# Expert and shared biases folded into other products, and the rows' doubled part copied by ACT

### What is the reference?

```python
scores = softmax(xt @ gate_w + gate_b)
s = scores + bias
...                       # groups and experts chosen: idx, four per token
w_full = zeros.at[rows, idx].add(scores[idx] * 2.5)
up  = silu(einsum('td,edh->teh', xt, Wu) + bu)
gt  = einsum('td,edh->teh', xt, Wg) + bg
act = up * gt * w_full[:, :, None]
y   = einsum('teh,ehd->td', act, Wd) + w_full @ bd
sh  = silu(xt @ sWu + sbu) * (xt @ sWg + sbg)
return x + y + sh @ sWd + sbd
```

### What was edited?

The up and gate biases become two extra rows (high and low part) under the second block's weights in a new tile `wb2`; the matching two rows of the low part `hl_l` are set to one, so that the last product of an up/gate chain adds the bias. For this DVE's split into low parts is done in two instructions, and ACT copies the weight rows into `wb2` (two experts a pair, at first). The down biases of all experts are added once per token, in the shared pairs, by a product of the token's 17 routing weights (`wkeep`, transposed by TensorE, copied by ACT into `wt`) with `bdn`, both in f32. The table making loses its one-hot part, initial rows are sent after the scatters have landed instead of beside them, and the doubled 64 features are copied by ACT instead of GpSimd, straight after the normalization.

```diff
 # tensor: products of a pair
-                    mm(o, hot[j], bug[:, :], start=True, stop=False)
-                    mm(o, high[:, A], w[j](WA_H, WA_L), start=False, stop=False)
-                    mm(o, low[:, A], w[j](WA_H, WA_L), start=False, stop=False)
+                    mm(o, high[:, A], w[j](WA_H, WA_L), start=True, stop=False)
                     mm(o, high[:, A], w[j](WA_L, WB), start=False, stop=False)
                     mm(o, high[:, B], w[j](WB, WD_H), start=False, stop=False)
-                    ins = mm(o, low[:, B], w[j](WB, WD_H), start=False, stop=True)
+                    pe.wait_ge(S["low_ready"], q + 1)
+                    mm(o, low[:, A], w[j](WA_H, WA_L), start=False, stop=False)
+                    pe.wait_ge(S["lowB_ready"], q + 1)
+                    ins = mm(o, low[0:DB + 2, B], w2[j], start=False, stop=True)
...
+                if kind == "shared":
+                    for j in range(2):
+                        ins = tr(AT_[q % 2][0:ES, (2 + j) * P:(3 + j) * P], wkeep[:, g * TPG + 2 * i + j, :])
...
-                    mm(o, hot[j], bdn[:, :], start=True, stop=False)
-                    mm(o, a_h[:, q % 2, c], w[j](WD_H, WD_L), start=False, stop=False)
+                    if shared:
+                        mm(o, wt[:, q % 2, c], bdn[0:ES, :], start=True, stop=False)
+                    mm(o, a_h[:, q % 2, c], w[j](WD_H, WD_L), start=not shared, stop=False)
 # vector: the low parts
-                v.tensor_tensor(hl_l[:, q % 2, :], XT[q % 2][:, :], hl_h[:, q % 2, :].bitcast(F32), ALU.subtract).then_inc(S["low_ready"], 1)
+                if q == 0:
+                    own.link(v.memset(hl_l[DB:DB + 2, :, 2 * P:4 * P].bitcast(F32), 1.0))
+                for part, done in ((np.s_[:, 0:2 * P], "low_ready"), (np.s_[0:DB, 2 * P:4 * P], "lowB_ready")):
+                    rows, cols = part
+                    v.tensor_tensor(hl_l[rows, q % 2, cols], XT[q % 2][rows, cols], hl_h[rows, q % 2, cols].bitcast(F32), ALU.subtract)\
+                     .then_inc(S[done], 1)
 # scalar
+                if SEQUENCE[q][0] == "shared":
+                    copy(wt[:, q % 2, :], AT_[q % 2][0:ES, 2 * P:4 * P], "wt_ready")
...
+            def low_weights(e):
+                copy(wb2[0:DB, e, :], wx[0:DB, e, WB:WB + 2 * HID], "wb_ready")
...
+                    act.wait_ge(S["x2n_act"], 3 * (turn + 1))
+                    act.wait_ge(S["x2n_dve"], 2 * (turn + 1))
+                    buf = rowbuf[turn % 2]
+                    copy(buf[:, :, P + DB:WCOL], buf[:, :, P:P + DB], "dup_ready")
 # gpsimd
-                if s == 8:
-                    buf = rowbuf[turn % 2]
-                    pool.wait_ge(S["x2n_act"], 3 * (turn + 1))
-                    pool.wait_ge(S["x2n_dve"], 2 * (turn + 1))
...
-                    pool.tensor_copy(buf[:, :, P + DB:WCOL], buf[:, :, P:P + DB]).then_inc(S["dup_ready"], 1)
 # sync: initial rows
-                sp.wait_ge(S["table_ready"], 3 * (g + 1))
+                sp.wait_ge(S["table_ready"], 2 * (g + 1))
+                for k in range(2):
+                    sp.wait_ge(S[f"scattered{2 * g + k}"], 16 * TPG * TOPK // 2)
```

### What does the profiler show before the change?

The page is one execution under the profiler, slowest core; times in us unless marked ns, Lnnn a source line. Parts: engine busy times, 40 slices in busy tenths (PEclk is TensorE's granted clock), DMA queues, the critical chain, the costliest instruction groups (busy, mean ns, idle before and its releaser), DMA issues.

```text
span 875.3 us, 18111 instructions
## 1 busy us (share of the span) xinstructions
PE 692.1 (79%) x4912; PEld 616.1 (70%) x4912; DVE 561.6 (64%) x2118; ACT 325.1 (37%) x797; POOL 463.8 (53%) x703
## 2 busy tenths in 40 slices
PE   3668999698999999977549699999999999990000
PEld 3556878487877778756549699999999999990000
DVE  2744575567686867574456457777777777764655
ACT  1206351344444444332114235555555555550000
POOL 7784999271726363636577303666666666661000
PEclk8959997779898989887759889999999999995555
DMA  5300000342424341313355534555555555545785
GB/s 166 105 3 19 19 1 1 130 144 83 153 91 148 104 152 46 119 48 112 104 180 176 173 107 130 160 160 166 157 165 160 160 159 160 160 123 200 243 253 187
DMA packets 69970, 112.15 MB, mean 128 GB/s; under 512 B 12028, under 2 KB 53826, under 8 KB 69602
## 3 DMA queue, kind: packets, MB, share of 16 engines
q1 hardware_dynamic: 47538, 66.52, 25.5%
q0 software_dynamic: 16768, 40.72, 13.4%
q10 hardware_dynamic: 5568, 3.76, 1.4%
HBM read 61.84 MB, written 51.62 MB: 130 GB/s over the span
## 4 chain that ended last, share of the span: by engine, by line
PE 62%; DVE 11%; POOL 9%; DMA 8%; SPq 4%; issue 3%; ACT 3%; POOLq 0%; DVEq 0%; ACTq 0%
PE bank L1347 12%; DMA yt<-ytok 5%; PE bank L1571 4%; PE bank L1572 3%; PE bank L1573 3%; PE bank L1574 3%; PE bank L1575 3%; PE bank L1576 3%; PE bank L1594 2%; PE bank L1593 2%; PE bank L1595 2%; PE bank L1407 2%; PE bank L1592 2%; PE bank L1389 2%; PE bank L1485 2%
## 5 line engine op out<-in xcount | busy, mean ns | idle before, releaser
L781 POOL DMA_INDIRECT ytok<-ysb,yidx x168 | 161.1, 959 | 142.9 <-DVE yidx L1311 113.1
L761 POOL DMA_INDIRECT xs<-rowbuf,slot_i x160 | 156.0, 975 | 71.3 <-issue 47.1
L1283 DVE TENSOR_TENSOR hl_l<-bank,hl_h 128x512 fp32r<-128x512 f32 x104 | 71.8, 691 | 6.7
L1294 DVE TENSOR_TENSOR a_l<-bank,a_h 128x256 fp32r<-128x256 f32 x104 | 44.1, 424 | 43.9 <-ACT a_h L792 43.5
L1288 DVE TENSOR_TENSOR act_t<-bank,glu 128x256 f32<-128x256 f32 x104 | 44.1, 424 | 43.2 <-ACT glu L921 43.0
L1347 PE MATMUL bank<-ident,xr 128*128 128x128 f32 x416 | 63.9, 278 | 9.7 <-DMA xr<-xd 9.7
L921 ACT ACTIVATE glu<-bank 128x256 f32<-128x256 f32 x104 | 39.9, 384 | 77.2 <-PE bank L1576 71.7
L792 ACT CAST a_h<-bank 128x256 fp32r<-128x256 f32 x104 | 38.8, 373 | 75.2 <-PE bank L1347 75.2
L792 ACT CAST hl_h<-bank 128x512 fp32r<-128x512 f32 x104 | 61.7, 594 | 8.1 <-PE bank L1347 8.1
L1572 PE MATMUL bank<-wx,hl_h 128*128 (+1 forms) x208 | 61.8, 297 | 0.0
L1573 PE MATMUL bank<-wx,hl_l 128*128 (+1 forms) x208 | 58.5, 281 | 0.0
(11 more groups left out here) (391 smaller groups left out, 2057.8 us busy)
## 6 DMA issues: line engine op xcount, KB each, us to landing
xr<-xs SPq DMA_DIRECT2D x168, 144.0 KB
yt<-ytok SPq DMA_DIRECT2D x32, 384.0 KB
xd<-rowbuf SPq DMA_DIRECT2D x8, 640.0 KB, 3.5
xr<-xd SPq DMA_DIRECT2D x20, 256.0 KB
patch_sb<-in_patches_dram SPq DMA_DIRECT2D x8, 384.0 KB
out_dram<-ot ACTq DMA_DIRECT2D x32, 96.0 KB
ytok<-ysb,yidx POOLq DMA_INDIRECT x168
xs<-rowbuf,slot_i POOLq DMA_INDIRECT x160, 2.5
```

The costliest lines, as they stand in the source:

```text
L761: pool.indirect_dma_start(out=xs[turn // GT], in_=rowbuf[turn % 2][:, t, :], in_offset=None, out_offset=bass.IndirectOffsetOnAxis(ap=slot_ ...
L781: pool.indirect_dma_start(out=ytok, in_=ysb[:, n % SLOTS_Y, j, :], in_offset=None, out_offset=bass.IndirectOffsetOnAxis(ap=yidx[:, n % SLO ...
```

### What were the times without the change?

| | |
|---|---|
| median of three runs | 872.77 us (871.66 to 874.09) |
| profiled execution | 877.09 us, span 875.3 us |
| TensorE / DVE / ACT / GpSimd busy | 79% / 64% / 37% / 53% |
| expert pairs, TensorE busy in 560 to 640 us | 80.00 of 80.00 us, granted clock 1.00 |
| DVE / ACT / GpSimd in the same stretch | 57.89 / 42.66 / 49.43 us |
| shared pairs | first bias products 2.90 us apart (481.29 and 484.19 us) |
| row transposes waiting for a load of xr from xd | 9.7 us, once |
| last stretch, 800 to 876 us | TensorE 0, DVE 47.54 us, DMA engines 73% busy |

### What was predicted before the run?

The prediction took TensorE to set the pace in the expert pairs, with DVE having to follow. From 872.8 us it took 31 for expert pairs, added 3 for the shared stage and took 3 for the last turns: 842 us, range 832 to 857.

### What happened to the run time?

The kernel now needs 1.8% more time.

The kernel took 888.27 us (median, 886.50 to 890.63) against 873.13 us of the kernel before in the same comparison; the ratio is 1.0177, 95% interval 1.0147 to 1.0206. The forecast was 842 us: the change made the kernel slower, not faster.

What follows compares the result with a forecast made beforehand.

Steps and rivals of the forecast that it cites:

- a forecast gain of 31: Expert pairs: 84 pairs, each 0.37 us shorter at about 2.71 us, were to take 31 us off the kernel.
- the term that decided the sign: Shared pairs: two products fewer, but two transposes and two full f32 bias products more, perhaps +0.3 us each, an estimate.
- +3 us for this whole stage: Shared stage: counted where SP issues the initial-row transfers for 15.3 us and now also waits for the scatters; +3 us.
- four products of about 0.1 us: Expert pairs on TensorE: two up/gate biases at 0.11 us and two down biases at 0.10 us go, 0.42 us together.
- 0.05 us of new waiting: Expert pairs: allowance for new waiting on top of TensorE's 2.66 us, giving about 2.71 us a pair.
- the way over silu, product and activation transposes just fits: Expert pairs: the way from last up/gate product to activation transposes fits behind shortened down products and row transposes; 0.05 us waiting allowed.
- 0.16 us a pair for the split subtraction: DVE in expert pairs: one 691 ns subtraction becomes two, together about 0.85 us; work per pair rises to 2.41 us.
- The rival: DVE's longer in-order round keeps expert pairs at 3.08 us, shared pairs cost 0.5 us more: about 883 us; slower: chance 0.05.
- the 3 us forecast for the last turns: Last turns: ACT's doubled copy and GpSimd's earlier scatters can shorten them by about 3 us.

### Why was the prediction wrong?

The change made the kernel slower, 888.27 us against 873.13, because the down bias moved into a product that costs six times as much as the one it replaced, and because the time that the removed products left on TensorE was taken by a register read. The first made up 12.4 of the 16.2 us by which the expert pairs started later: with that product in fp32r over 128 rows they started 12.4 us earlier again. The second left 6.3 us of a forecast gain of 31; with the read moved the stage gained 28.9.

**The shared pairs: the term that decided the sign.** The forecast put a shared pair at +0.3 us, for two more transposes and two f32 bias products. Its sum had only +3 us for this whole stage, the waits of SP's queue included, although 20 pairs at +0.3 would make 6. This term is the step that failed: the pair went from 2.90 to 4.19 us, +1.29. A bias product, 0.11 us as an fp32r product with a one-hot column over 128 rows, cost 0.69 us as an f32 product over 17 rows. With fp32r over 17 rows it cost 0.46 us and the pair 3.72; with fp32r over 128 rows, the rows behind the 17th zero, it cost 0.11 and the pair 3.20, and the first expert scatter came 12.4 of the 16.2 us earlier again. So the size of the product mattered as much as its type. The mechanism was named (full f32), the row count was not, and the sum took an estimate where no row of the profile before had a product of that kind. The trace shows where the time goes, on the weight loads: the load of the 17-row product and that of its successor start together with their products instead of 0.1 us ahead. The Trainium skill, page "TensorEngine Tiling (Array Packing)", section "Key Properties", says that "Changing tiling mode (not just tile) drains the TensorE". The measured steps agree with that: a bias product took 0.46 us with 17 rows and 0.11 with 128, and a product with 66 rows in the up/gate chain took the usual step of 0.12 us. That the 17-row product changed the mode is not shown; the runs show that its row count made the cost. The Trainium skill, page "FP8 and Floating Point Precision", section "TensorE Precision Notes", counts four passes for true FP32; here the f32 product was recorded as two instructions, which says nothing of passes, and fp32r saved 0.23 us.

**The expert pairs: right about the work, wrong about the round.** The forecast took four products of about 0.1 us out of 3.08 us and allowed 0.05 us of new waiting, 2.71 us. The pair took 3.00. The second step that failed is the claim that the way over silu, product and activation transposes just fits. It left out an instruction that the profile does not count as busy: TensorE reads the pair's table entries into registers between the activation transposes and the up/gate products, behind the wait for the activations. Before the change TensorE still had the row transposes to do when the activations were ready, and only 0.16 us of the read showed; with the down products shortened, the activations come just in time, and 0.49 us show. That is 0.33 us more, and 2.66 us (3.08 less the four products) and 0.33 are the 3.00 measured. With the read moved one pair ahead and behind the up/gate products, the pair took 2.75 us and the expert stage 229.3 us, 28.9 less than before the change, with the change's other parts in place. That this is close to the forecast 31 is in part chance: the forecast's 2.66 us still held the 0.16 us of the read that the kernel before paid, and the moved read left a new gap of about 0.27 us in front of the down products of many pairs. That kernel took 863.81 us, 0.9872 of the kernel before, in spite of its slow shared pairs. The Trainium skill, page "DMA: Bandwidth & Descriptors", section "Latency and other measured facts", gives `tensor_load` a floor of about 600 ns. The trace does not name the instruction of the read; if it is that one, it took a little less here, as in the kernel before only 0.54 us lie between the end of the activations, behind whose wait the read stands, and the next weight load.

**DVE: a cost that was mostly not there.** The forecast added 0.16 us a pair for the split subtraction, as two instructions of about 0.42 us, and named it as the strongest way to a slower kernel. The two overlap: 0.75 us against 0.69. The pair at 2.75 us with both subtractions in place shows that they did not set the pace. The rival gave nearly the right total, 883 us, by luck: it had shared pairs at +0.5 us where they took +1.29, and expert pairs held at 3.08 us by DVE, where the register read held them at 3.00.

**The stages around.** The initial rows were expected to wait for the scatters. They did not: the last scatter was issued at 482.6 us, the rows from 492.7, 6.1 us later than before the change, since they queue behind the shared pairs' slower loads. Whether the 3 us forecast for the last turns came is open: the last up/gate product of the first shared pair started at 454.84 us instead of 459.34, 4.5 us earlier, but kernels that are the same up to there differ by 3.0 to 3.7 us (459.34 and 455.69 us in the kernel before without and with the moved read, 453.31 and 456.34 in the changed kernel with the read moved in two ways). From there 20 pairs at +1.29 us make 25.8, of which 4.5 were hidden in a wait for a load (9.7 us before, 5.2 after); with the 4.5 us of the earlier start that comes to +16.8, and +16.2 were measured. The final summing, which the change does not touch, took 84.5 us instead of 82.4 in the profile; in the profiles of the six other kernels it took 79.9 to 83.3, so most of the 2.1 us is what varies there anyway.

### What carries over to other kernels?

When products are taken off the busiest engine, follow the round from its product over the other engines back to its next product, and put in every register read and wait that stands in program order between; here a read behind a wait was exposed as soon as the engine was no longer late. Place such reads where work is queued behind which they can pass, one step ahead if need be. A bias that is moved into a rarer product is not cheaper by count alone: look at the rows and the number type of the new product beside its neighbours, and keep the row count of the neighbours, with zeros, where the rows are there anyway. In this case that took a product from 0.46 to 0.11 us.

### What did the hardware show that was not expected?

- A product of 17 rows between products of 128 rows took 0.46 us in fp32r, the same product over 128 rows (mostly zeros) 0.11 us. A product of 66 rows cost nothing extra.
- Removing work from TensorE raised the visible price of one register read from 0.16 to 0.49 us a pair, and in the kernel before the read could be moved as well: one run of it took 862.92 us beside a median of 875.39.
- Moved ahead of the row transposes in the changed kernel, the same read left a gap of 0.2 to 0.3 us there; behind ten queued products there was none in front of the row transposes, and one of 0.27 us on average in front of the down products of 48 pairs, whose cause was not tried.
- After a wait of 7.5 us for a load, TensorE's granted clock was 0.50 (1.2 instead of 2.4 GHz) for 22 us in one execution, and a shared pair took 6.52 us instead of 3.72.
- Two DVE subtractions of 425 and 406 ns in a row occupied 0.75 us.
